# A graph layer on one core: first LayerNorm in groups of five tiles, shared by two engines; weight norms and query statistics moved

## The diff under test

The first LayerNorm goes by groups of five tiles: statistics of a group, then the rows of the group before it; VectorE normalizes the even tiles, ScalarE the odd ones (x times 1/std plus a bias of minus mean over std), between its copies. `weight_norms(0)` and `set_scale(0)` stand within the loop over the key tiles, after tiles 11 and 12, with `window_pairs` behind them; the sum over partitions goes to free columns of bank 7, between the products of the edge fields. In the query's stage `bn_stats` of an attention row stands behind the query's product `qn`, and `bn_aggr` one turn later. TensorE waits for the flag only ahead of the query's loop.

```diff
@@ -265,11 +265,14 @@
             .rearrange("p (k t c) -> p k t c", k=KH, t=L + 1)
 
 
+        def norm_place(l):
+            return ps[1][:, 0:3] if l else ps[7][:, HG + 64:HG + 67]
+
         def y_bank(l, t):
             return ps[t % 2] if l == 0 else ps[(0, 1, 6, 7)[t % 4]]
 
         names = """x_last_loaded wmix_loaded mixvec_loaded edges_loaded bias_loaded
-        const_ready iota_ready x_bn x_stat var_done std_done rstd_done xn_ready xt_done xt_copied
+        const_ready iota_ready x_bn x_stat var_done std_done rstd_done xn_ready xn_odd xt_done xt_copied
         kv_done k_copied kmax_done kmaxb_ready kshift_done kexp_done v_copied v_ones ctx_done
         ctx_norm ctx_tr ctx_trc ctxw_done ctxw_copied
         q_done qmax_done qsub_done qexp_done qsum_done qrec_done qn_done qt_done qt_copied
@@ -468,7 +471,8 @@
                 .then_inc(S["kmaxb_ready"], 1)
 
             pool.wait_ge(S["mixvec_loaded"], 32)
-            pool.wait_ge(S["xn_ready"], NT)
+            pool.wait_ge(S["xn_ready"], NT // 2)
+            pool.wait_ge(S["xn_odd"], NT // 2)
             for t in range(NT):
                 ins = nc.gpsimd.tensor_tensor(X[:, t, :], X[:, t, :], bfb, ALU.add)
             ins.then_inc(S["bf_added"], 1)
@@ -535,16 +539,27 @@
 
         @block.scalar
         def _(act):
-            def transposed_copies(done, copied, dest):
-                for t in range(NT):
-                    act.wait_ge(S[done], t + 1)
-                    nc.scalar.copy(dest[:, :, col(t)], ps[t % 2][:, 0:D].rearrange("p (k n) -> p k n", k=KH)) \
-                        .then_inc(S[copied], 1)
-
-
-            act.wait_ge(S["var_done"], 1)
-            nc.scalar.activation(rstd[:, :], mean[:, :], ACT.Sqrt).then_inc(S["std_done"], 1)
-            transposed_copies("xt_done", "xt_copied", hT)
+            def group_std(g):
+                tiles = slice(g * XT, (g + 1) * XT)
+                act.wait_ge(S["var_done"], g + 1)
+                nc.scalar.activation(rstd[:, tiles], mean[:, tiles], ACT.Sqrt).then_inc(S["std_done"], 1)
+
+            group_std(0)
+            group_std(1)
+            for t in range(NT + 2):
+                if t % XT == 0 and 2 <= t // XT + 1 < NT // XT:
+                    group_std(t // XT + 1)
+                if t % 2 and t < NT:
+                    act.wait_ge(S["rstd_done"], 2 * (t // XT) + 2)
+                    if t >= 2:
+                        act.wait_ge(S["xt_done"], t - 1)
+                    nc.scalar.activation(xn[:, 1], X[:, t, :], ACT.Identity, scale=rstd[:, t:t + 1],
+                                         bias=mean[:, t:t + 1]).then_inc(S["xn_odd"], 1)
+                if t >= 2:
+                    act.wait_ge(S["xt_done"], t - 1)
+                    nc.scalar.copy(hT[:, :, col(t - 2)],
+                                   ps[t % 2][:, 0:D].rearrange("p (k n) -> p k n", k=KH)) \
+                        .then_inc(S["xt_copied"], 1)
 
 
             for t in range(NT):
@@ -708,16 +723,16 @@
             dve.wait_ge(S["iota_ready"], 3)
             nc.vector.tensor_copy(ident_h[:, :], ident[:, :]).then_inc(S["ident_done"], 1)
 
-            def norm_stats(data, ready, done, stats):
-
-                for t in range(NT):
+            def norm_stats(data, ready, done, stats, tiles):
+
+                for t in tiles:
                     ready(t)
                     if t >= 2:
                         dve.wait_ge(S[stats], t - 1)
                     nc.vector.bn_stats(bn6[:, t % 2, :], data[:, t, :]).then_inc(S[done], 1)
                     dve.wait_ge(S[done], t + 1)
                     nc.vector.bn_aggr(stat[:, t, :], bn6[:, t % 2, :]).then_inc(S[stats], 1)
-                dve.wait_ge(S[stats], NT)
+                dve.wait_ge(S[stats], tiles[-1] + 1)
 
 
             def x_ready(t):
@@ -726,16 +741,32 @@
                 if t == NT - 1:
                     dve.wait_ge(S["x_last_loaded"], 16)
 
-            norm_stats(X, x_ready, "x_bn", "x_stat")
-            nc.vector.tensor_scalar(mean[:, :], stat[:, :, 1], EPS, None, ALU.add).then_inc(S["var_done"], 1)
-            dve.wait_ge(S["std_done"], 1)
-            nc.vector.reciprocal(rstd[:, :], rstd[:, :]).then_inc(S["rstd_done"], 1)
-            dve.wait_ge(S["rstd_done"], 1)
-            for t in range(NT):
-                if t >= 2:
-                    dve.wait_ge(S["xt_done"], t - 1)
-                nc.vector.tensor_scalar(xn[:, t % 2], X[:, t, :], stat[:, t, 0:1], rstd[:, t:t + 1],
-                                        ALU.subtract, ALU.mult).then_inc(S["xn_ready"], 1)
+            def group_stats(g):
+                tiles = slice(g * XT, (g + 1) * XT)
+                norm_stats(X, x_ready, "x_bn", "x_stat", range(g * XT, (g + 1) * XT))
+                nc.vector.tensor_scalar(mean[:, tiles], stat[:, tiles, 1], EPS, None, ALU.add) \
+                    .then_inc(S["var_done"], 1)
+
+            def group_rows(g):
+                tiles = slice(g * XT, (g + 1) * XT)
+                dve.wait_ge(S["std_done"], g + 1)
+                nc.vector.reciprocal(rstd[:, tiles], rstd[:, tiles]).then_inc(S["rstd_done"], 1)
+                dve.wait_ge(S["rstd_done"], 2 * g + 1)
+                nc.vector.scalar_tensor_tensor(out=mean[:, tiles], in0=stat[:, tiles, 0], scalar=-1.0,
+                                               in1=rstd[:, tiles], op0=ALU.mult, op1=ALU.mult) \
+                    .then_inc(S["rstd_done"], 1)
+                for t in range(g * XT, (g + 1) * XT):
+                    if t % 2 == 0:
+                        if t >= 2:
+                            dve.wait_ge(S["xt_done"], t - 1)
+                        nc.vector.tensor_scalar(xn[:, 0], X[:, t, :], stat[:, t, 0:1], rstd[:, t:t + 1],
+                                                ALU.subtract, ALU.mult).then_inc(S["xn_ready"], 1)
+
+            group_stats(0)
+            for g in range(1, NT // XT):
+                group_stats(g)
+                group_rows(g - 1)
+            group_rows(NT // XT - 1)
 
 
 
@@ -857,7 +888,7 @@
             def set_scale(l):
 
                 dve.wait_ge(S["norm_sum"], l + 1)
-                total = ps[1][:, 0:3]
+                total = norm_place(l)
                 step(nc.vector.tensor_tensor(bound[:, 1:2], bound[:, 0:1], total[:, 1:2], ALU.mult))
                 power_below(bound[:, 1:2], scale[:, l, :])
                 step(nc.vector.tensor_tensor(y_scale[:, l:l + 1], scale_f[:, l, 0:1], h_scale_f[:, l, 1:2], ALU.mult))
@@ -887,14 +918,15 @@
                     other_fields()
                 if t == ST + 2:
                     start_rows()
-                if t == FT + 4:
+                if t == FT - 1:
+                    dve.wait_ge(S["bias_loaded"], 48)
+                    step(nc.vector.memset(bound[:, :], float(D)))
+                    step(nc.vector.memset(h_scale_f[:, 0, :], 1.0))
+                    weight_norms(0)
+                if t == FT:
+                    set_scale(0)
                     window_pairs()
 
-            dve.wait_ge(S["bias_loaded"], 48)
-            step(nc.vector.memset(bound[:, :], float(D)))
-            step(nc.vector.memset(h_scale_f[:, 0, :], 1.0))
-            weight_norms(0)
-            set_scale(0)
             dve.wait_ge(S["counted_all"], 1)
             step(nc.vector.tensor_scalar(counted[0:1, 1:2], ps[7][0:1, 0:1], float(E), None, ALU.is_equal))
             nc.vector.tensor_copy(flag[0:1, 1:2], counted[0:1, 1:2]).then_inc(S["graph_flag"], 1)
@@ -922,7 +954,7 @@
             def spread(ap):
                 return ap.unsqueeze(2).to_broadcast([P, HEADS, DH])
 
-            for t in range(NT + 3):
+            for t in range(NT + 4):
                 now, was, b, c = t < NT, 1 <= t <= NT, t % 2, (t - 1) % 2
                 if now:
                     dve.wait_ge(S["q_done"], t + 1)
@@ -941,20 +973,20 @@
                 if was:
                     dve.wait_ge(S["qsum_done"], t)
                     nc.vector.reciprocal(qmx[:, c, 2, :], qmx[:, c, 1, :]).then_inc(S["qrec_done"], 1)
-                if t >= 3:
-                    dve.wait_ge(S["att_copied"], t - 2)
-                    if t >= 5:
-                        dve.wait_ge(S["att_stats"], t - 4)
-                    nc.vector.bn_stats(bn6[:, b, :], att[:, t - 3, :]).then_inc(S["att_bn"], 1)
+                if t >= 4:
+                    dve.wait_ge(S["att_bn"], t - 3)
+                    nc.vector.bn_aggr(stat[:, t - 4, :], bn6[:, c, :]).then_inc(S["att_stats"], 1)
                 if was:
                     dve.wait_ge(S["qrec_done"], t)
                     if t >= 3:
                         dve.wait_ge(S["qt_done"], t - 2)
                     nc.vector.tensor_tensor(heads(qn[:, c]), heads(qs[:, c]), spread(qmx[:, c, 2, :]),
                                             ALU.mult).then_inc(S["qn_done"], 1)
-                if t >= 3:
-                    dve.wait_ge(S["att_bn"], t - 2)
```

(20 more changed lines are left out.)

## What the kernel has to compute

```python
xn = _layernorm(x, axis=-1)                       # x: 2500 x 256, float32
x = x + gnn(xn, edge_index, W0..W2, Wf, bf) + mix(xn[None], Wqkv, Wout, gamma)[0]
x = x + ffn(_layernorm(x, axis=-1)[None], ...)[0] # a gated recurrence over the 2500 rows

def mix(x, Wqkv, Wout, gamma):                    # 8 heads of 32
    q, k, v = jnp.split(x @ Wqkv, 3, axis=-1)     # then cut into heads
    q = softmax(q, axis=-1) * SCALE               # over the 32 columns of a head
    k = softmax(k, axis=2)                        # over all rows
    context = jnp.einsum('bhnd,bhne->bhde', k, v)
    out = jnp.einsum('bhde,bhnd->bhne', context, q)
    return _layernorm_gamma(out @ Wout, gamma)

def gnn(x, edge_index, ...):                      # three edge convolutions over 42500 sorted edges
    for W, b in ((W0, b0), (W1, b1), (W2, b2)):
        h = relu(edge_conv(h, src, dst, W, b)); xs.append(h)
    return concatenate(xs, axis=-1) @ Wf + bf
```

## The kernel as it stood

| stretch (us) | what | PE busy | DVE busy | ACT busy | POOL busy | granted PE clock |
|---|---|---|---|---|---|---|
| 0 to 30.4 | first LayerNorm, transposes | 10.88 | 19.89 | 8.93 | 4.64 | 1.00 |
| 30.4 to 100.8 | keys, values, edge fields, norms | 54.37 | 38.52 | 14.24 | 3.17 | 0.86 |
| 100.8 to 120 | key softmax, context | 15.79 | 17.06 | 8.32 | 14.56 | 0.88 |
| 120 to 172 | query's stage | 42.65 | 37.50 | 21.24 | 28.01 | 0.97 |
| 172 to 265 | one-hots and adjacency | 73.34 | 90.02 | 67.71 | 5.51 | 0.98 |
| whole span | | 1109.1 | 831.2 | 437.4 | 57.6 | 0.778 |

### Profiler output for the unedited kernel

One profiled execution on the slowest core, in us unless ns is written; L12 is line 12 of the kernel. 1 busy time (PEld: TensorE's weight loads), 2 busy tenths in 40 slices (PEclk: granted clock), 3 DMA queues, 4 the chain that ended last, 5 costly groups with the idle time before them and its releaser, 6 DMA issues.

```text
span 1297.1 us, 38874 instructions
## 1 busy us (share of the span) xinstructions
PE 1109.1 (86%) x13815; PEld 752.0 (58%) x13815; DVE 831.2 (64%) x2683; ACT 437.4 (34%) x1727; POOL 57.6 (4%) x87
## 2 busy tenths in 40 slices
PE   3877878789999999999888887558979999799995
PEld 2445645544444444444556665447868888688883
DVE  6648789975553345212767777667777777777775
ACT  2213457711121112101165555443333333333331
POOL 1005630000000000000000000000000000000000
PEclk9988999999999999999968888555555555555555
DMA  7000000000000000000000000000000000000002
GB/s 210 1 0 1 1 2 1 2 17 1 0 9 9 1 0 9 0 1 17 25 1 1 0 0 2 1 0 2 0 3 2 0 0 0 3 2 0 0 1 81
DMA packets 14759, 13.02 MB, mean 10 GB/s; under 512 B 2168, under 2 KB 14428, under 8 KB 14684
## 3 DMA queue, kind: packets, MB, share of 16 engines
q1 hardware_dynamic: 14684, 11.99, 3.1%
HBM read 9.43 MB, written 2.56 MB: 9 GB/s over the span
## 4 chain that ended last, share of the span: by engine, by line
PE 39%; DVE 28%; ACT 13%; issue 6%; DVEq 1%; ACTq 0%
PE bank L1490 20%; DVE Yp L1190 9%; PE bank L1589 7%; DVE Yp L1200 6%; DVE rz L1010 5%; ACT Yp L678 5%; ACT Yp L673 4%; PE bank L1548 3%; PE bank L1397 3%; ACT Yp L671 3%; PE bank L1515 2%; PE bank L1566 1%; PE bank L1511 1%; DVE Yp L1205 1%; DVE X L984 1%
## 5 line engine op out<-in xcount | busy, mean ns | idle before, releaser
L1490 PE MATMUL bank<-AT,Yp 128*128 (+2 forms) x1200 | 257.5, 376 | 2.7 <-DVE Yp L972 2.4
L1589 PE MATMUL bank<-Yp,rz 128*128 128x32 f16 x3744 | 155.2, 188 | 92.2 <-DVE Yp L1205 48.6
L1566 PE MATMUL bank<-AT,ident_h 128*128 (+1 forms) x1878 | 203.2, 225 | 1.2 <-DVE AT L1159 1.2
L1589 PEld LDWEIGHTS bank<-Yp,rz 128*128 128x128 f16 x3744 | 124.0, 103 | 135.2 <-DVE Yp L1205 71.3
L1490 PEld LDWEIGHTS bank<-AT,Yp 128*128 (+1 forms) x1200 | 117.0, 98 | 141.6 <-issue 5.6
L1190 DVE TENSOR_TENSOR_SCAN Yp<-Yp 128x128 f32<-128x128 f32 x312 | 132.5, 425 | 96.4 <-ACT Yp L673 92.7
L1575 PE MATMUL bank<-Yp,rz 128*128 (+1 forms) x4800 | 175.6, 189 | 0.0
L1566 PEld LDWEIGHTS bank<-AT,ident_h 128*128 128x128 f16 x1878 | 150.5, 105 | 19.4 <-issue 1.6
L1575 PEld LDWEIGHTS bank<-Yp,rz 128*128 128x128 f16 x4800 | 156.7, 105 | 6.0
L671 ACT ACTIVATE Yp<-bank 128x64 f32<-128x64 f32 x312 | 70.7, 227 | 208.7 <-PE bank L1589 208.7
L678 ACT ACTIVATE Yp<-Yp 128x64 f32<-128x64 f32 x312 | 81.8, 262 | 125.1 <-DVE Yp L1190 125.1
(11 more groups left out here) (225 smaller groups left out, 1274.2 us busy)
## 6 DMA issues: line engine op xcount, KB each, us to landing
out<-X SPq DMA_DIRECT2D x4, 512.0 KB
X<-in_x SPq DMA_DIRECT2D x3, 640.0 KB, 5.9
Wcat<-in_L_gnn_Wf SPq DMA_DIRECT2D x4, 256.0 KB, 4.2
AT<-in_L_mix_Wqkv SPq DMA_DIRECT2D x1, 768.0 KB, 8.6
Wcat<-in_L_gnn_W SPq DMA_DIRECT2D x3, 256.0 KB, 4.7
Wd<-in_L_gnn_W SPq DMA_DIRECT2D x3, 256.0 KB, 5.6
AT<-in_src SPq DMA_DIRECT2D x1, 640.0 KB
AT<-in_dst SPq DMA_DIRECT2D x1, 640.0 KB
```

The costliest lines, as they stand in the source:

```text
L1490: ins = nc.tensor.matmul(ps[base + k][:, 0:w], lhs, rhs, start=start and part == 0, stop=stop and part == 1)
L1566: nc.tensor.matmul(ps[2 * g + u % 2][:, 0:GW], ident_h[:, :], part, start=q == 0, stop=False, skip_group_check=True)
L1589: ins = nc.tensor.matmul(bank[:, o:o + CH], Vhi[:, k, col(b)], chunks(new_h[u % 2], 1, shift)[:, k], start=False, stop=k == KH - 1, skip_g ...
```

## Timing with the edit

Faster: a run takes 1.7% less time than it did.

The changed kernel takes 1275.65 us (median of 4 runs, 1275.29 to 1276.38) against 1298.51 us; the ratio is 0.9829, 95% interval 0.9812 to 0.9846. That is 22.9 us less, where about 10 were forecast and the range ended at 1282.5. The profiled execution took 1276.38 us, its span is 1274.7 us.

What follows compares the result with a forecast made beforehand. One long chain of stages on one core, changed in the first 176 us, with savings passing through to the end: +2 (LayerNorm) - 5.3 (edge stage) - 7 (query stage) = about -10, giving 1288.2 us, range 1282.5 to 1293.5.

Steps and rivals of the forecast that it cites:

- the three terms that were forecast: First LayerNorm about 2 us longer, edge stage 5.3 us shorter, query stage 7 us shorter; together about -10.
- the step that failed: Edge stage: GpSimd's all-reduce runs from 90.76 until 98.72, so moving 10.2 us of norms and scales saves only 2.1 us.
- The last maximum: Edge stage: field work finishes earlier, so the last key maximum comes some 3.2 us sooner, right behind the last key product.
- The query's stage: Statistics last cut the 2.55 us period by up to 0.48 a tile x 18.5 = 8.9 us; minus 7 after GpSimd's share.
- a collision with GpSimd: Query stage: GpSimd's two-input product, now beside VectorE's instead of in its pause, may take back some 2 us.
- TensorE's need: Query stage: the period less TensorE's own wait for the normalized query, 2.55 - 8.7 / 18 = 2.07 us a tile.
- The first LayerNorm: Kernel's start: serial loop of about 1.58 us for two tiles against 1.21; early start eaten up, end about 2 us later.

## Afterwards

### Why the prediction was wrong

The direction was right, and the signs of the three terms that were forecast; the size was not, 10 us forecast and 22.9 measured. Of the 12 us that were missing, 7.3 are in the stage of the keys and edge fields, 2.7 in the key's shifts and 2.7 in the query's stage, less 0.5 at the first LayerNorm. The main cause of the measured outcome is two stretches of VectorE's program that lay bare on the path, the weight norms and the wait of the attention rows' statistics. Putting the attention rows' statistics back ahead of the query's product cost 13.2 us in the changed kernel (1288.9 against 1275.65), and that order alone in the old kernel brought 13.4 (1285.0 against 1298.4; 9.9 us of it inside the query's stage of the trace). Putting the weight norms and scales back behind the last key maximum cost 10.8 us (1286.4); in its trace the first shift came 8.6 us later and the stage of the shifts was 3.3 us longer.

**This is the step that failed: of the 10.2 us of norms and scales between the last key maximum and the first shift, only 2.1 were said to be exposed, the rest hidden behind GpSimd's all-reduce of that maximum.** The trace of the kernel before shows the all-reduce on GpSimd at 90.76 us for 1.08 us and GpSimd's next instruction at 98.72, after 6.87 us of idle time put down to "issue". I took the idle time for a part of the all-reduce. The changed kernel shows that it isn't: its all-reduce runs from 89.59 to 90.68, VectorE's shift, which waits for it, starts at 90.71, and GpSimd's next instruction comes at 98.25. The row of the all-reduce was right as printed. So nearly all of the 10.2 us of norms was exposed: from the last maximum to the first shift the kernel before took 10.2 us, the changed one 1.3, 8.9 less. With the norms put back the first shift moved from 90.7 to 99.3 us. The Trainium skill (GPSIMD Engine Reference, 2.1 Instruction dispatch) says that the first call of newly loaded GpSimd code pays a load of about 6 us for which the profile shows no instruction. The gaps here, 6.7 to 7.7 us in seven kernels, are of that kind and somewhat longer; that they are a code load is not shown by any run.

**The last maximum was to come 3.2 us sooner.** It came 3.6 us sooner after the first key product (60.2 us before, 56.5 after). Right: the edge windows had kept VectorE busy past the last key, and now it waits 0.33 us for that key.

**Nothing was forecast for the key's shifts; they brought 2.7 us.** The stage from the first shift to the context's sums went from 17.8 to 15.1 us. A shift is VectorE's subtraction of the maximum from a tile of keys, with both inputs in SBUF; it took 0.94 us beside GpSimd's two-input additions and 0.43 without. In the kernel before nearly all of the 20 shifts ran beside the additions; in the changed one VectorE starts 7.5 us ahead of GpSimd, and more than half run free. In the kernel before VectorE had no idle time from the first shift to the last, so their length was the stage's:

```profile
100.81 16.15 DVE L906 TENSOR_TENSOR AT<-AT 128x256 f32<-128x256 f32 x20
```

In the changed kernel all 20 took 13.9 us, waits for ScalarE and TensorE included. This was readable before the result: the line's 20 shifts stood at 0.94 us where VectorE's operation of the same shape, the key maximum, took 0.42. Moving the additions out of the way, in the kernel with the norms put back, shortened every shift to 0.43 and the kernel by 2.6 us (1283.8 against 1286.4). The move of the norms also let TensorE's second query product run ahead of the flag, so that the first context product followed the first shift after 1.0 us instead of 2.0; since VectorE was full in the kernel before, this is at most a small part of the 2.7, and no run has it alone. The Trainium skill agrees (GPSIMD Engine Reference, 1 Specifications): the SBUF interfaces are shared, with contention for VectorE's instructions that have two SBUF inputs.

**The query's stage was to give 7 us, the 8.9 of its period less 2 for a collision with GpSimd.** It gave 9.7. The period fell from 2.55 to 1.96 us, below the 2.07 that I had worked out as TensorE's need from its own wait of 8.7 us; TensorE kept up, busy without a break from 117 to 127 us, and VectorE is the limit now, without an idle row there. The subtracted 2 us never came. GpSimd's two-input product, which was to collide with VectorE's, fell beside VectorE's subtraction, which reads one input from PSUM, and stayed at 0.73 us. VectorE's own two-input product stayed at 0.42 us beside GpSimd's one-input subtraction, and it was GpSimd's that got longer, 1.10 us against 0.92. What did come was a slower start: from the context's sums to the first transposed query 7.2 us against 6.0. TensorE's granted clock was 0.50, the 1.2 GHz level, from 109 to 113 us of that stretch, and four products in it took 2.07 us where the same four took 1.13 in the kernel before, at a clock of 1.00.

**The first LayerNorm was to lose 2 us; it lost 2.47.** The reason was right: an odd tile goes through ScalarE's normalization, the transposes and ScalarE's copy in series, 1.76 us for two tiles where two buffers on VectorE took 1.21. I had 1.58: ScalarE's normalization with scale and bias took 0.60 us and not the 0.42 of its exponentials. With the groups kept and all rows on VectorE the stage ended 2.1 us earlier (key products at 30.8 us against 32.9), and with the old LayerNorm put back at 30.5.

The stages add up: +2.47 - 12.57 - 2.70 - 9.73 = -22.5 us at the end of the query's stage, and the span is 22.4 us shorter. What stays open is 2 to 3 us in the comparisons of whole kernels. Undoing the query's order cost 13.2 us where its period explains 11; 1.5 us of the rest lie at the stage's end, at a granted clock of 0.50. The old LayerNorm gave back 5.4 us where its own stage explains 2.4; of the rest, 1.2 us lie where the granted clock differs, and 1.6 in the first key products, which ran slower in the changed kernel though the granted clock is 1.00 in both traces. No run holds TensorE's pace fixed.

### What to carry to other kernels

Idle time on an engine behind an instruction is not a part of that instruction: ask when the reader of its result could have started, not when the engine did its next thing. Price a stretch of work by where its own engine is the last to arrive, and look for rows whose duration is twice that of the same shape elsewhere, since their cost depends on what another engine does at that moment. Handing every second tile to another engine lost 2.1 us here, because that engine already had a step in the same tile's chain: count the serial loop of one buffer, not the sum of work of each engine.

### What the runs showed of the hardware

- GpSimd's instruction after an all-reduce began 7.8 to 8.8 us after the all-reduce's start in each of the seven kernels whose additions stand behind it, though the all-reduce itself took 1.08 to 1.09 us and in the changed kernel VectorE's reader of its result started 0.03 us after its end.
- VectorE's two-input float32 operation on 128x256 in SBUF took 0.43 us alone and 0.94 beside GpSimd's two-input one; beside GpSimd's one-input operation it stayed at 0.42, and GpSimd's went from 0.92 to 1.10. GpSimd's two-input addition slowed too, from 0.73 us alone to 0.90 beside VectorE's.
- TensorE's pace at a given place of the same program is not the same from kernel to kernel. With one and the same LayerNorm ahead of them, the first 36 key products took 17.39 us in one kernel and 15.72 in another, with a granted clock of 1.00 in both. The same 22 edge products took 6.03 us at 0.50 throughout in the changed kernel and 4.79 in the one with the query's order undone, whose program is the same up to there and whose clock rose to 0.91 in the last third. Four runs of one kernel spread over 6.8 us. A difference of 2 or 3 us between two kernels of this kind needs its stage in the trace beside the total.
